# Last three experts of the first feed-forward layer in token-tile pairs, attention begun on the first pair, and new forms of two attention steps

### What is the reference?

```python
x = x + 0.5 * ffn(layernorm(x))   # mixture of 8 experts, top 2, weights as below
x = x + attn(layernorm(x))        # 16 heads of 8, causal
x = x + 0.5 * ffn(layernorm(x))   # the same ffn again
# ffn:
h = x @ W_in + b_in
probs = softmax(h @ W_gate + b_gate); top 2, scaled to sum 1 -> route (0 elsewhere)
mid = relu(h @ W1[e] + b1[e])     # 128 -> 512, all e
out = (sum over e of route[:, e] * (mid @ W2[e] + b2[e])) @ W_out + b_out
# attn:
scores = (q @ k.T) * rel_emb[clip(|i - j|, 0, 16)]   # multiplied, not added
scores = where(j > i, -inf, scores)
ctx = softmax(scores / sqrt(8)) @ v;  out = ctx @ Wo + bo
```

### What does the change do?

- Experts 5 to 7 of the second chunk run first for tiles 4 and 5 (256 tokens), then for tiles 6 and 7: six units in place of three. All twelve projections of the tiles 0 to 3 are made beside them, two to a unit. The layer norm of tiles 4 and 5 runs on VectorE beside the last two units, and their transposes and first projections close the layer.
- The even keys are projected in two halves, and every spread of keys is cut in halves, given to VectorE (group 0), ScalarE (first halves) and GpSimd (second halves). The attention begins on the first halves. The layer norm, transposes, projections, keys and values of tiles 6 and 7 are events among its steps (`LATE_INPUT`).
- `MA`: an identity matmul first puts the queries into the same accumulation as the turned maximum, and ScalarE copies the sum back; before, VectorE added the two. Stages with s = 0 skip it, and GpSimd's split of the maximum.
- The division by the sums is done on VectorE with two 32x32-block transposes, a reciprocal and a product; before, with eight small matmuls, a ScalarE expansion, four transposing matmuls and a VectorE product per block of four stages.
- Products with the values follow the score products in batches of two.

The core of the diff:

```diff
+        SPLIT = 5
+        FFN_UNITS = {1: [(0, e, 0, TPC) for e in range(EXPERTS)] + [(1, e, TPC, TPC) for e in range(SPLIT)]
+                        + [(1, e, t0, TPC // 2) for t0 in (TPC, TPC + TPC // 2) for e in range(SPLIT, EXPERTS)],
+                     2: [(c, e, *CHUNKS[2][c]) for c in range(2) for e in range(EXPERTS)]}
+        NARROW = EXPERTS + SPLIT
+        HALF_DONE = NARROW + EXPERTS - SPLIT
+        LAST_UNIT = len(FFN_UNITS[1]) - 1
+        def units_back(n, q):
+            return 1 if n == 1 and q <= NARROW else 2
+        def units_of(n, q, first, last):
+            width = P * FFN_UNITS[n][q][3]
+            start = width * (q % 2) if width < CHUNK else 0
+            return mid32[:, first:last, start:start + width]
...
+            for q, (c, e, _, _) in enumerate(FFN_UNITS[n]):
+                up(q)
+                if e == ROUTE_AT[n, c]:
+                    route_rows(c)
+                if n == 1 and q >= NARROW:
+                    attn_pe_project(pe, 2 * (q - NARROW))
+                if q:
+                    down(q - 1)
+                if n == 1 and c == 0 and e < EXPERTS - 2:
+                    pe_fold(pe, e + 2)
+                if (n, c, e) == (1, 1, 3):
+                    attn_pe_input(pe, 0)
+                if (n, c, e) == (2, 0, 1):
+                    pe_event(pe, "O", LAST_BLOCK)
+                if e == ROUTE_AT[n, c] + 1:
+                    bias_sum(c)
+                if c == 0 and 4 <= e <= 6:
+                    (pe_ffn_transposes, pe_ffn_hidden, pe_ffn_gate)[e - 4](pe, n, 1)
+                if n == 1 and q >= NARROW:
+                    attn_pe_project(pe, 2 * (q - NARROW) + 1)
+                if n == 1 and q == LAST_UNIT:
+                    attn_pe_input(pe, 1)
+            down(len(FFN_UNITS[n]) - 1)
...
+                        if q == HALF_DONE + 1:
+                            dve.wait_ge(f["added"], HALF_DONE)
+                            small = dve_layer_norm(dve, TPC, TPC // 2, a["xn_ready"])
...
+                        if NARROW <= q < HALF_DONE + 1:
+                            attn_dve_project(dve, 2 * (q - NARROW))
...
+                    if n == 1 and q >= NARROW:
+                        if q > HALF_DONE:
+                            attn_dve_project(dve, 2 * (q - NARROW))
+                        attn_dve_project(dve, 2 * (q - NARROW) + 1)
+                        if q == NARROW:
+                            attn_dve_keys(dve, 0, ODD)
+                        if q == LAST_UNIT:
+                            attn_dve_input(dve, 1)
+            if n == 2:
+                add(len(FFN_UNITS[2]) - 1)
+            else:
+                attn_dve_project(dve, EVEN)
+                attn_dve_keys(dve, 0, EVENS)
+                add(LAST_UNIT)
...
+        INPUTS = ((0, TPC), (TPC, TPC // 2), (TPC + TPC // 2, TPC // 2))
...
+        def attn_dve_keys(dve, g, parity):
+            if parity == ODD:
+                dve.wait_ge(s_lo, PIECES)
+                dve.wait_ge(s_lo2, EXPERTS)
+            wait_key(dve, g, parity, 0)
             for j in range(4):
-                head = c1[:, K1["head"].start + j:K1["head"].start + j + 1]
-                ins = act.activation(key_place(i, j), keys_full(i).rearrange("p (s k) -> p s k", k=P), ACT.Identity,
-                                     scale=head)
+                ins = dve.tensor_scalar(key_place(g, j, parity, 0), key_source(g, parity, 0), head_rows(j), None, ALU.mult)
+            ins.then_inc(a["k_first"], 1)
+        def attn_act_keys(act, g, parity):
+            act.wait_ge(s_lo, PIECES)
+            act.wait_ge(s_lo2, EXPERTS)
+            wait_key(act, g, parity, 0)
+            for j in range(4):
+                ins = act.activation(key_place(g, j, parity, 0), key_source(g, parity, 0), ACT.Identity, scale=head_rows(j))
             ins.then_inc(a["k_second"], 1)
-        def attn_dve_keys(dve, i):
-            dve.wait_ge(s_lo, PIECES)
-            dve.wait_ge(s_lo2, EXPERTS)
-            dve.wait_ge(a["pr_done"], i + 1)
-            for j in range(4):
-                head = c1[:, K1["head"].start + j:K1["head"].start + j + 1]
-                ins = dve.tensor_scalar(key_place(i, j), keys_full(i).rearrange("p (s k) -> p s k", k=P),
-                                        head, None, ALU.mult)
-            ins.then_inc(a["k_first"], 1)
+        def attn_pool_keys(pool, g, parity, pair):
+            pool.wait_ge(s_lo2, EXPERTS)
+            wait_key(pool, g, parity, 1)
+            for j in (2 * pair, 2 * pair + 1):
+                ins = pool.tensor_tensor(key_place(g, j, parity, 1), key_source(g, parity, 1),
+                                         head_rows(j).unsqueeze(2).to_broadcast([P, 2, P]), ALU.mult)
+            ins.then_inc(a["k_ready"], 1)
...
+        PV_LAG, PV_BATCH = 2, 2
...
+        LATE_INPUT = {0: [("L2", 3)], 2: [("L2", 2)], 3: [("L2", 1), ("KA", 4)], 4: [("L2", 0), ("KA", 5)],
+                      5: [("IT", 2), ("ITA", 2)], 6: [("ITD", 2), ("KA", 6)], 7: [("P", 0), ("PA", 0), ("KA", 7)],
+                      8: [("PD", 0), ("KB", 0)], 9: [("P", 1), ("PA", 1), ("KB", 1)], 10: [("PD", 1), ("KB", 2)],
+                      11: [("P", 2), ("PA", 2)], 12: [("PD", 2), ("KB", 3)], 13: [("P", 3), ("PA", 3)],
+                      14: [("PD", 3), ("KB", 4)], 15: [("V2", 2), ("V2A", 2)], 16: [("KB", 5)], 18: [("KB", 6)],
+                      19: [("KB", 7)], 22: [("KB", 8)], 23: [("KB", 9)], 24: [("KB", 10)], 25: [("KB", 11)],
+                      29: [("KB", 12)], 30: [("KB", 13)], 31: [("KB", 14)], 32: [("KB", 15)]}
...
-                if i >= PV_LAG:
-                    values(i - PV_LAG)
+                if units_done % PV_BATCH == 0:
+                    values_before(units_done - PV_LAG)
...
+                g, s = STAGES[i]
+                if s == 0:
+                    return
+                n = lowered_by(i)
+                pe.wait_ge(a["m4_ready"], n)
                 wait_bank(pe, 7)
-                pe.matmul(bank[7][:, 0:P], M4[:, i % RING, :], ident_bf[:], start=True, stop=True,
+                pe.matmul(bank[7][:, 0:P], ident_bf[:], QF[:, g, P * s:P * (s + 1)], start=True, stop=False,
+                          skip_group_check=True)
+                pe.matmul(bank[7][:, 0:P], M4[:, i % RING, :], ident_bf[:], start=False, stop=True,
                           skip_group_check=True).then_inc(a["mt_full"], 1)
-                reader[7] = (a["mt_done"], i + 1)
+                reader[7] = (a["mt_done"], n)
...
+            elif kind == "MA":
+                g, s = STAGES[i]
+                if s == 0:
+                    return
+                act.wait_ge(a["mt_full"], lowered_by(i))
+                act.activation(QF[:, g, P * s:P * (s + 1)], bank[7][:, 0:P], ACT.Identity).then_inc(a["mt_done"], 1)
...
+                lowest = nmax
+                if STAGES[i][1]:
+                    n, lowest = lowered_by(i), nmr
...
+                                   lowest[:, r, :].unsqueeze(2).to_broadcast([P, 4, BAND]),
...
-            elif kind == "NX":
-                act.wait_ge(a["rec_ready"], i + 1)
-                if i:
-                    act.wait_ge(a["rb_full"], i)
-                act.activation(rexp[:].rearrange("p (k r) -> p k r", r=32),
-                               rec[:].unsqueeze(2).to_broadcast([P, 4 * QS, 32]),
-                               ACT.Identity).then_inc(a["rexp_ready"], 1)
...
-            elif kind == "N":
-                b = block_bank(i)
-                pe.wait_ge(a["cs_ready"], i + 1)
-                wait_bank(pe, b)
-                for k in range(QS):
-                    ins = pe.matmul(bank[b][:, 4 * k:4 * k + 4], cs[:, i % 2, P * k:P * (k + 1)], sum_rows,
-                                    start=(k == 0), stop=True, skip_group_check=True)
-                ins.then_inc(a["den_full"], 1)
-                reader[b] = (a["rec_ready"], i + 1)
...
-            elif kind == "N2":
-                b = block_bank(i)
-                pe.wait_ge(a["rexp_ready"], i + 1)
-                wait_bank(pe, b)
-                for k in range(QS):
-                    ins = pe.matmul(bank[b][:, P * k:P * (k + 1)], rexp[:, P * k:P * (k + 1)], ident,
-                                    start=(k == 0), stop=True, is_transpose=True, skip_group_check=True)
-                ins.then_inc(a["rb_full"], 1)
-                reader[b] = (a["ctxn_ready"], i + 1)
...
-            elif kind == "MA":
-                g, s = STAGES[i]
-                qs = slice(P * s, P * (s + 1))
-                dve.wait_ge(a["mt_full"], i + 1)
-                dve.tensor_tensor(QF[:, g, qs], bank[7][:, 0:P], QF[:, g, qs], ALU.add).then_inc(a["mt_done"], 1)
...
+        def normalise(dve, i):
+            blocks = turned.rearrange("p (c r) -> p c r", r=32)
+            dve.wait_ge(a["cs_ready"], i + 1)
+            yield from gap(dve, dve.transpose(turned, cs[:, i % 2, :]))
+            yield from gap(dve, dve.reciprocal(rec[:], blocks[:, :, HD]))
```

(120 more changed lines are left out.)

244 lines of the change are left out of this document (101 added, 143 removed).

### What did one profiled run look like?

One profiled execution on the slowest core, in us unless ns is written; L12 is line 12 of the kernel. 1 busy time (PEld: TensorE's weight loads), 2 busy tenths in 40 slices (PEclk: granted clock), 3 DMA queues, 4 the chain that ended last, 5 costly groups with the idle time before them and its releaser, 6 DMA issues.

```text
span 300.0 us, 7731 instructions; the slowest of 8 cores (296.1 to 300.0 us)
## 1 busy us (share of the span) xinstructions
PE 265.0 (88%) x2985; PEld 191.1 (64%) x3010; DVE 224.2 (75%) x680; ACT 195.2 (65%) x359; POOL 106.3 (35%) x125
## 2 busy tenths in 40 slices
PE   0599999999999999856899989999999999698794
PEld 0376877677668667423666656665666697596794
DVE  4446999888899999979666786779684067668665
ACT  2349998788998988616345435644648687366682
POOL 6333013000050065755998533333233033233341
PEclk9999999999999999969799999999999999799999
DMA  6994000000000000000000000000000000000000
GB/s 142 236 291 156 3 3 2 0 2 3 0 2 3 0 2 3 0 0 1 2 2 1 2 2 3 0 2 3 2 0 2 2 3 0 3 0 2 20 2 17
DMA packets 3219, 6.94 MB, mean 23 GB/s; under 512 B 240, under 2 KB 1904, under 8 KB 3184
## 3 DMA queue, kind: packets, MB, share of 16 engines
q1 hardware_dynamic: 3184, 6.45, 8.0%
HBM read 6.19 MB, written 0.26 MB: 22 GB/s over the span
## 4 chain that ended last, share of the span: by engine, by line
PE 52%; DVE 20%; ACT 10%; POOL 7%; issue 5%; DMA 4%; SPq 1%; ACTq 0%; DVEq 0%; POOLq 0%
PE PS L1194 7%; ACT shared L567 5%; PE PS L443 4%; DVE mid_lo L670 4%; PE PS L458 4%; PE PS L1176 4%; PE PS L444 4%; PE PS L461 4%; PE PS L460 4%; DMA stage_km<-w 4%; PE PS L442 4%; ACT mid_hi L570 3%; PE PS L1179 3%; POOL shared L1279 3%; PE PS L301 3%
## 5 line engine op out<-in xcount | busy, mean ns | idle before, releaser
L567 ACT ACTIVATE shared<-PS,par 128x512 f32<-128x512 f32 (+1 forms) x128 | 72.3, 591 | 13.3 <-PE PS L444 11.8
L1242 ACT ACTIVATE PT<-PS 128x512 f32<-128x512 f32 x80 | 47.6, 598 | 45.8 <-PE PS L1176 22.3
L458 PE MATMUL PS<-weights,mid_hi 128*128 128x128 bf16 x384 | 66.8, 220 | 6.3 <-DVE mid_lo L670 4.7
L460 PE MATMUL PS<-weights,mid_hi 128*128 128x128 bf16 x384 | 66.7, 220 | 0.0
L461 PE MATMUL PS<-weights,mid_lo 128*128 128x128 bf16 x384 | 66.6, 220 | 0.0
L670 DVE TENSOR_TENSOR mid_lo<-shared,mid_hi 128x512 bf16<-128x512 f32 x80 | 58.3, 737 | 6.0 <-ACT mid_hi L570 5.2
L570 ACT ACTIVATE mid_hi<-PS,par 128x512 bf16<-128x512 f32 x64 | 46.1, 720 | 0.0
L458 PEld LDWEIGHTS PS<-weights,mid_hi 128*128 128x128 bf16 x384 | 37.8, 98 | 9.9 <-issue 6.2
L443 PE MATMUL PS<-t_lo,weights 128*128 128x512 bf16 (+1 forms) x128 | 43.0, 336 | 0.9 <-issue 0.3
L444 PE MATMUL PS<-t_hi,weights 128*128 128x512 bf16 (+1 forms) x128 | 42.8, 334 | 0.0
L460 PEld LDWEIGHTS PS<-weights,mid_hi 128*128 128x128 bf16 x384 | 37.8, 98 | 1.8
(11 more groups left out here) (147 smaller groups left out, 471.2 us busy)
## 6 DMA issues: line engine op xcount, KB each, us to landing
stage_km<-w SPq DMA_DIRECT2D x8, 512.0 KB, 13.0
par<-p SPq DMA_DIRECT2D x1, 904.5 KB, 11.6
X<-x SPq DMA_DIRECT2D x2, 256.0 KB, 7.4
c<-k SPq DMA_DIRECT2D x1, 297.0 KB, 4.5
out<-X SPq DMA_DIRECT2D x2, 128.0 KB, 1.8
par<-p SPq DMA_DIRECT2D x1, 236.5 KB, 5.5
```

The lines of the kernel that those rows point to most:

```text
L458: pe.matmul(o, m_h, w2_hi[:, e, ht, :], start=(ht == 0 and t == 0), stop=False, skip_group_check=True)
L460: pe.matmul(o, m_h, w2_lo[:, e, ht, :], start=False, stop=False, skip_group_check=True)
L567: act.activation(units_of(n, c, q, ht, ht + 1)[:, 0, :], bank[ht][:, 0:width], ACT.Relu, bias=b1[:, HT * e + ht:HT * e + ht + 1]).then_inc ...
L1242: act.activation(PT[:, i % RING, :, :], bank[4 + i % 2].rearrange("p (j q) -> p j q", j=4), ACT.Exp).then_inc(a["exp_done"], 1)
```

### How long did it take before?

| | before |
|---|---|
| device time, median of 3 (lowest to highest) | 301.95 us (301.83 to 301.96) |
| the profiled execution's own time | 301.84 us |
| span of its profile (slowest core) | 300.0 us |
| spans of the 8 cores | 296.1 to 300.0 us |
| PE busy | 265.0 us (88%) |
| DVE busy | 224.2 us (75%) |
| ACT busy | 195.2 us (65%) |
| POOL busy | 106.3 us (35%) |

### What was predicted before the run?

Order, with no engine saturated for long, was taken to bound the kernel around the change. A steady part 13 us earlier, plus perhaps 5 us from the division, less about 4 us given back, made 14 us: 288 us, between 281 and 295.

### Faster or slower?

The edit cost 0.73% of the run time.

| | before | after |
|---|---|---|
| device time, median | 301.89 us | 304.02 us (303.64 to 304.22) |
| ratio to before, 95% interval | | 1.0073 (1.0055 to 1.009) |
| span of the profile, slowest core | 300.0 us | 301.8 us |
| PE / DVE / ACT / POOL busy | 265.0 / 224.2 / 195.2 / 106.3 us | 253.1 / 231.1 / 204.1 / 94.7 us |

The kernel became 0.7% slower, although TensorE is busy for 12 us less.

A forecast was written before the change was run, and what follows sets the result against it.

The forecast's parts named there:

- the attention's steady part: Steady alternation of scores and values, before from 148.7 us; claimed to begin near 136 us, 13 us earlier.
- Step 1: Last experts on ScalarE: half-width copies add 5.0 us, six more projections 4.2 us, so the layer ends near 130 us.
- Step 2: After the layer: first products, maximum, GpSimd's subtraction and first unit take an estimated 5 to 6 us.
- Step 3: In the attention: identity matmuls and the late pair's work give back about 4 us.
- Step 4: In the attention: the division's small matmuls go, 3.2 us for three blocks, with transposes and waits perhaps 5 us.
- The strongest way to the other side: Half-key copies load GpSimd in the attention, copies and keys ScalarE; early units starve 15 us or more, about 304 us.

### Why was the prediction wrong?

**What was forecast and what came.** 288 us was forecast, 14 us faster; measured were 304.02 us, ratio 1.0073 (1.0055 to 1.009). The change has two halves with opposite signs, and each was run by itself. The new attention steps alone (division on VectorE, queries lowered by the identity matmul and ScalarE, value products in pairs) took 296.67 us beside 301.73 us, 5.1 us faster. The split of the last experts alone took 308.89 us, 7.2 us slower. The step that failed is the forecast that the attention's steady part would begin 13 us earlier, and in it above all the estimate of 5 to 6 us from the end of the layer to the first unit: the way took 11.7 us, and the first Exp came 0.7 us later than before.

**The main cause** is that the split brings the attention no sooner (first Exp at 145.3 us, with the split alone as well, before at 144.6 us), and moves work of the last two token tiles among its steps. With this work left out (layer norm, transposes, projections and values of the late pair) the kernel took 0.9857 of the time before (298.34 beside 302.58 us), against 1.0073 with it: 6.5 us, nearly all that the split loses. How the 6.5 us come about inside the attention is shown only in part. TensorE's waits for VectorE's maxima and band products from 145 to 235 us are 8.4 us in the changed kernel and 6.5 us without the late work (6.9 us with the new steps alone, 1.3 us before), so they account for some 2 us. The late work's own matmuls come to an estimated 2 us of TensorE's time, from the trace's starts (twelve 0.11 us apart, six 0.06 us apart, two transposes). The rest isn't traced to one engine.

**Step 1, the layer ends 9 us later: a little short.** The forecast put its end near 130 us: 5.0 us more for half-width ScalarE copies, by 466 ns against 723 ns, and 4.2 us for six more projections. The last copy of the layer moved by 9.9 us, from 116.7 to 126.6 us, but that this is the size that was forecast is partly luck. In sequence the copies start 0.36 and 0.57 us apart, so 48 less 24 of them cost 3.6 us and not 5.0; the six projections at 0.57 us make 3.4; and about as much came from a wait that the forecast did not have. ScalarE stood still for 4.7 us at the first narrow units, where two such gaps took 1.3 us before:

```profile
103.49 0.69 ACT L925 ACTIVATE pr_hi<-PS,c 128x512 bf16<-128x512 f32 x1 [1.45 <-PE PS L916]
107.47 0.69 ACT L925 ACTIVATE pr_hi<-PS,c 128x512 bf16<-128x512 f32 x1 [3.29 <-PE PS L916]
```

The last matmul came at 133.6 us, not 130. The transposes of the finished pair stand in TensorE's order ahead of the last expert's second product, and they waited for VectorE. In the chain:

```profile
131.05 0.67 DVE QF L936
131.76 0.53 PE PS L267 x2
133.63 0.11 PE PS L912
```

Line L267 is these transposes, L936 the projection that frees their accumulation bank, L912 the first projection of the pair; the last expert's product runs between the last two lines.

**Step 2, the attention's first unit 5 to 6 us after the layer: this is the term that failed.** From the last matmul of the layer to the first Exp it took 11.7 us (133.6 to 145.3 us), and the first Exp came at 145.3 us, against 144.6 us before. Before, the same way took 23.5 us; so it did shrink by 11.8 us, but the layer gave back 12.5. What was left out of the estimate is the order of VectorE's own list, which fills 8.0 of the 11.7 us (134.5 to 142.5 us). A projection, four key copies, the last expert's sum, three further projections and the beginning of the late norm come one after another before it reads the first maximum at 139.08 us; then come the maxima and band products of the first stage, with four small products of the late norm between them. From 140 to 145 us VectorE is busy for 4.83 of 5 us. Behind the maximum, 2.8 us go to GpSimd's split of it, its turn on TensorE, ScalarE's copy and the first score product. The late pair's norm isn't the main reason: without the late work the way from the last matmul to the first Exp still took 10.3 us. And the trace before could have told: there the way from the first maximum to the first Exp alone took 6.6 us (138.0 to 144.6 us), more than the whole estimate. A hole in TensorE's row was taken for free time, though VectorE, which ends it, was full.

**Step 3, the late pair's work gives back 4 us, with the identity matmuls: too small.** Left out, the late pair's work alone gave 6.5 us. From the first Exp to the seventh the changed kernel needs 11.2 us, 8.3 us without the late work, the kernel with the new steps alone 6.3 us, the kernel before 7.4 us. One piece can be read directly, in the timelines of GpSimd and of VectorE in the changed kernel:

```profile
143.40 1.89 POOL L1322 TENSOR_TENSOR shared<-shared,nmr 128x1024 f32<-128x1024 f32 x1
147.05 1.90 POOL L1322 TENSOR_TENSOR shared<-shared,nmax 128x1024 f32<-128x1024 f32 x1 [1.76 <-DVE nmax L1378]
```

```profile
143.27 0.16 DVE L256 SCALAR_TENSOR_TENSOR rstd<-newton,rstd 128x2 f32<-128x2 f32 x1
143.47 1.84 DVE L253 SCALAR_TENSOR_TENSOR newton<-rstd 128x2 f32<-128x2 f32 x1
145.34 0.16 DVE L255 TENSOR_TENSOR newton<-newton,var_eps 128x2 f32<-128x2 f32 x1
...
146.82 0.15 DVE L1378 TENSOR_REDUCE nmax<-mxp 128x4 f32<-128x4 f32 x1
```

A product of two columns takes 1.84 us in place of 0.16, and ends with GpSimd's subtraction (143.40 + 1.89 = 145.29 us). GpSimd's next subtraction then has to wait 1.76 us for the maximum (L1378) that stands behind this product in VectorE's list: two engines hold up each other in turn. It comes again at 193 us, where GpSimd's subtraction, and then its key copies, now put off into the attention, meet the layer norm of the next feed-forward layer:

```profile
193.34 1.79 DVE L253 SCALAR_TENSOR_TENSOR newton<-rstd 128x2 f32<-128x2 f32 x1
195.16 0.54 DVE L255 TENSOR_TENSOR newton<-newton,var_eps 128x2 f32<-128x2 f32 x1
195.73 0.54 DVE L256 SCALAR_TENSOR_TENSOR rstd<-newton,rstd 128x2 f32<-128x2 f32 x1
```

```profile
193.22 1.89 POOL L1322 TENSOR_TENSOR shared<-shared,nmr 128x1024 f32<-128x1024 f32 x1
195.07 2.33 POOL L995 TENSOR_TENSOR stage_km<-Kfull,c 128x256 bf16<-128x256 bf16 x4
```

TensorE pays for it; its waits from 184 to 202 us (us in total, times, longest):

```profile
PE PS L1187 <- DVE mxp L1360: 3.3, 2, 3.0
PE PS L1190 <- DVE mxp L1368: 1.4, 1, 1.4
```

But this second place is no part of the 6.5 us: the kernel without the late work has the same wait of 3.0 us there, and the kernel with the new steps alone one of 1.9 us. With the 18 small products of both norms left out the kernel took 300.26 us, 3.8 us less. How much of this belongs to the late pair's norm was not measured apart; in the trace its stretch is one product, 1.84 us in place of 0.16.

**Step 4, the division's removed matmuls are worth 5 us: the size came, the term is not shown.** All new attention steps together were worth 5.1 us. That is the division less the identity matmuls, which the forecast had counted with the 4 us given back, and with the stages that skip the lowering and the batches of two, which it had not priced; the division was not run by itself.

**The strongest way to the other side was half right.** The forecast gave it as GpSimd's and ScalarE's new work in the attention, with early units that starve for 15 us or more, and about 304 us. That time came, but by luck: from the first to the seventh Exp the changed kernel lost 3.8 us against before, not 15, and the start that was to be 13 us earlier did not come. Nor does GpSimd have too much to do. It works less than before (94.7 against 106.3 us), while VectorE works more (231.1 against 224.2 us). Leaving out ScalarE's key copies of two groups of heads gave 305.45 us, no gain, so these copies aren't the main cause either.

**What stays open:** the kernel that leaves out these key copies and the late work took 300.46 us, 2.1 us more than the one that leaves out only the late work, with intervals that just overlap; so the 6.5 us rest on one comparison that this one does not confirm. And the granted clock, 0.66 from 100 to 105 us in the profiled core of the changed kernel and 1.00 in that without the late work, goes with a hand-over that differs by some us between cores and executions; its share was not measured by itself.

### What carries over to other kernels?

A hole in TensorE's row is worth only what the engine that ends it has free: add up that engine's list, in program order, from the last matmul ahead of the hole to the first behind it, before a gain is written down. Work taken out of a hole must go somewhere; here, put among attention steps whose VectorE was already nearly full at the start, it cost 6.5 us, more than the 4 us that were allowed for it. Before a wait in the trace is called the cause of a loss, look for it in the kernel without the loss: the longest wait behind the stretched products stood there as well. In a change with several parts, run each half alone: here one half was worth 5 us and lay hidden under the other.

### What did the runs show of the hardware?

A VectorE operation on two columns with two inputs, 0.16 us alone, took up to 1.84 us beside a GpSimd operation, and ended with it; beside GpSimd's shorter key copies (2.33 us for four) it took 0.54 us. With these products left out, the two normalisations of the late pair, which read one tensor and take 0.34 us each alone, took 1.85 us in all beside a GpSimd subtraction, so it isn't only operations with two tensor inputs that wait:

```profile
146.07 1.85 DVE L262 TENSOR_SCALAR xn<-X,mv,rstd 128x128 f32<-128x128 f32 x2
```

```profile
145.69 1.89 POOL L1325 TENSOR_TENSOR shared<-shared,nmr 128x1024 f32<-128x1024 f32 x1
```

The band products, which take one operand from the accumulation memory, kept their pace beside GpSimd: in the changed kernel two of them start 0.33 us apart at 147.49 and 147.82 us, within GpSimd's subtraction from 147.05 to 148.95 us. So it isn't VectorE as a whole that slows down.

```profile
147.49 0.41 DVE L1368 CUSTOM_DVE_ANT_0 shared<-PS,A 128x256 f32<-128x256 f32 x1
...
147.82 0.42 DVE L1368 CUSTOM_DVE_ANT_0 shared<-PS,A 128x256 f32<-128x256 f32 x1
```

The Trainium skill, "SBUF — State Buffer", section "Who interferes with whom", says that a VectorE instruction with two SBUF inputs contends with a GpSimd instruction that reads SBUF, over a shared port pair that is an exclusive lock, and that issue order decides who blocks; the trace agrees for the products: the one that started 0.07 us behind a subtraction of 1.89 us took 1.84 us.

Half the width saved only 0.21 us of 0.57 us on ScalarE's copies in sequence. The Trainium skill, "ScalarE: Activation LUTs", section "What ACT_TABLE_LOAD costs", gives such an instruction with a pointer bias about 280 ns plus 0.833 ns a column; by an estimate from that figure, 256 columns fewer save 0.213 us, and the trace agrees with 0.21 us.
